# Two ring reads of an attention kernel go from VectorE to ScalarE, and the division by the row sums moves behind the cycle's maxima

## The chip, the cores and the metric

One core of one Trainium2 chip runs the kernel. The metric is the device time in microseconds (us) of one execution. The kernel before took 1689.37 us (median of 3 runs, 1688.85 to 1692.61). The engines by their short names: PE is TensorE, DVE is VectorE, ACT is ScalarE, POOL is GpSimd, SP is SyncE, which issues most DMAs.

## What is computed

Two transformer layers on x of 4 batches x 1024 tokens x 128 channels. Each has an attention with 16 heads of 8 channels, under a layer norm with modulation and added back to x through a gate. The first layer's other half is a linear layer on FP6-rounded activations, the second's a mixture of small experts. The change touches the attentions of both layers alone:

```python
attn = einsum(q, k) / sqrt(8)            # per head, 1024 x 1024
attn = where(causal_mask, -inf, attn)
attn = softmax(attn, axis=-1)
y    = einsum(attn, v)                   # then x = x + ga * y
```

The kernel does not form the softmax at once. It adds to each score the negated maximum of its row, takes the exponential, sums `probs @ [v, 1]`, and divides by the last column, which is the sum of the exponentials.

## The kernel before, in words

**Quads and cycles.** Four heads of one batch are a quad. There are 8 phases (4 batches in each layer) of 4 quads, so 32 quads (`QUADS`), and each quad takes 9 cycles (`NU`). The loop `for cycle in range(FIRST, LAST)` is written out by hand on every engine, in the same order, and semaphores join the engines. In each cycle PE computes the scores of 4 heads on 512 columns (`scores`, L1361 to L1373) into three banks of PSUM, ACT takes their exponentials (`exp`, L1115), POOL clears what lies above the diagonal (`clear`, L877), and PE weighs the values with the probabilities of the cycle before (`weigh`, L1375).

**The maxima run ahead.** For a quad that comes 13 cycles later (`LEAD`), PE forms the plain scores in two jobs of a cycle (`form_two`, L1334, with the triangular mask of `mask`, L1308, where the diagonal lies in the job), and DVE takes the negated maxima of each (`maximum`, L950, two reductions over 128 x 1024 or their equal). In a quad's last cycle of these, cycle 4, DVE splits the maxima into three bf16 parts (`split_max`, L962). In cycle 6 PE turns them (`turn_max`, L1344), DVE copies the turned maxima out of PSUM (`copy_max`, L979), and ACT issues two DMAs that put them into the operands (`store_max`, L1129), after the first exponential of cycle 7.

**The outputs.** ACT copies the sums of a quad out of their bank (`copy_out`, L1123), the second half in cycle 1 of the next quad. In cycle 2 (`OUT_CYCLE`) PE turns them with eight 128 x 128 transposes (`turn_out`, L1352). DVE takes the reciprocal of the 32 sums of each row (L992) and multiplies 256 values by them from PSUM into `Y` (L999; both in `divide`, L987). In the first layer POOL then multiplies `Y` with the gate and adds it to `X` (`add_output`, L884), in cycle 3; in the second layer PE turns `Y` later (`turn_y`, L1462).

**The ring.** The other four banks of PSUM are a ring of two places of two banks. Every job that is not scores or weighing goes through it, in the order of `ring_jobs` (L385): projections, turns of the linear layer, `max`, `out`, and the two forms of the cycle at its end. PE may write job J only when the reader of job J - 2 is done:

```python
def free(job):
    if job >= 2:
        by_act, count = READ[job - 2]
        pe.wait_ge(ring_act if by_act else ring_dve, count)
```

`BY_ACT` (L417) lists the kinds of job that ACT reads; `ring_act` and `ring_dve` count the reads of the two engines. `form_two` waits for both places before its first product, and where it has masks, puts those of the first form ahead of the second wait. So in cycle 2 the second form waits for the reader of `out`, and in cycle 6 for the reader of `max`.

**Order on the engines.** DVE's cycle starts with `copy_max` (cycle 6) or `divide` (cycle 2), then come the two maxima of the cycle, and then pieces of the norm, of the rotary embedding and of the linear layer (L1062 to L1111). ACT's cycle starts with its ring reads, then the four exponentials with `copy_out` and `store_max` between them, then norms and splits of the projections (L1253 to L1299). PE's cycle starts with projections and turns, then two heads' scores, `form_two`, two heads' scores and `weigh` (L1481 to L1520). Operands of a quad come by DMA from SP, from products that a phase's projection has stored; the first form of a quad is in cycle 5 and waits for them.

Of the kernel before, what the change touches and what calls it, by code (L numbers as in the profile page):

```python
# [22 lines left out]
P = 128  # L23
# [7 lines left out]
QH = 4  # L31
# [382 lines left out]
        yield "form", ahead, 2 * pair + 1  # L414


BY_ACT = ("x", "q", "k", "v", "linear_turn", "linear", "y_turn", "y")  # L417
JOB, READ = {}, []
for _cycle in range(FIRST, LAST):
    for _key in ring_jobs(_cycle):  # L420
# [104 lines left out]
def blocks(nc, d, k):  # L525
# [10 lines left out]
    with ExitStack() as ctx:  # L536
# [57 lines left out]
        summed = sem("a_summed")  # L594
        out_ready = sem("a_out")
        rcp = sem("a_rcp")

        e_turned = sem("e_turned")
        e_taken = sem("e_taken")
# [68 lines left out]
        with nc.Block() as block:  # L668
# [89 lines left out]
            def _(pool):  # L758
# [125 lines left out]
                def add_output(quad):  # L884
                    s, g = quad // NG, quad % NG
                    chans = slice(g * QH * DH, (g + 1) * QH * DH)
                    if quad == 0:
                        pool.wait_ge(k.mod_in, 16 * MOD_LOADS)
                    pool.wait_ge(ring_dve, read_count("out", quad))
                    y = Y[s % 2][:, :, chans]  # L890
                    x = k.X[:, s * TB:(s + 1) * TB, chans]
                    nc.gpsimd.tensor_tensor(y, y, bcast(k.mod_t[:, s, 0, chans], 1, TB), ALU.mult).then_inc(gated, 1)
                    pool.wait_ge(gated, quad + 1)
                    nc.gpsimd.tensor_tensor(x, x, y, ALU.add).then_inc(x_added, 1)
# [52 lines left out]
            def _(dve):  # L947
# [28 lines left out]
                    nc.vector.tensor_tensor(max_parts[:, :, 2, :], left[:, :, :], max_parts[:, :, 1, :],  # L976
                                            ALU.subtract).then_inc(parts_ready, 1)

                def copy_max(quad):  # L979
                    job = JOB["max", quad]  # L980
                    dve.wait_ge(ring_full, job + 1)
                    if quad:
                        dve.wait_ge(max_in, 2 * 16 * quad)
                    nc.vector.tensor_copy(max_t[:, :], ring(job, 0)[0:MAXROWS, 0:P // 2]
                                          .bitcast(BF16)).then_inc(ring_dve, 1)

                def divide(quad):  # L987
                    s, g = quad // NG, quad % NG
                    job = JOB["out", quad]
                    view = ring_pair(job).rearrange("p b (n h c) -> p (b n) h c", h=QH, c=32)  # L990
                    dve.wait_ge(ring_full, job + 1)
                    nc.vector.reciprocal(recip[:, quad % 2, :, :], view[:, :, :, DH]).then_inc(rcp, 1)  # L992
                    if 2 <= s < B + 2 and g == 0:
                        dve.wait_ge(x_added, NG * (s - 1))
                    if s >= B + 2 and g == 0:
                        dve.wait_ge(ring_full, JOB["y_turn", s - B - 2, CHUNKS - 1] + 1)
                    dve.wait_ge(rcp, quad + 1)
                    dst = Y[s % 2][:, :, g * QH * DH:(g + 1) * QH * DH]
                    nc.vector.tensor_tensor(dst.rearrange("p n (h c) -> p n h c", c=DH), view[:, :, :, 0:DH],  # L999
                                            bcast(recip[:, quad % 2, :, :], 3, DH), ALU.mult).then_inc(ring_dve, 1)  # L1000

                def rotate(s, u, w):
                    n = CHUNKS * (s - B) + u
# [57 lines left out]

                for cycle in range(FIRST, LAST):  # L1062
                    quad, c = cycle // NU, cycle % NU
                    if c == TURN_CYCLE and -1 <= quad < QUADS - 1:
                        copy_max(quad + 1)
                    if c == OUT_CYCLE and 1 <= quad <= QUADS:
                        divide(quad - 1)
                    ahead, pair = (cycle + LEAD) // NU, (cycle + LEAD) % NU
                    if 0 <= ahead < QUADS:
                        maximum(ahead, 2 * pair)  # L1070
                        maximum(ahead, 2 * pair + 1)
                        if pair == NU - 1:
                            split_max(ahead)
                    for s, u, step in project_steps(cycle):
                        if step == S_STATS and u == 0:
                            if rope(s):
# [37 lines left out]
            def _(act):  # L1114
# [8 lines left out]
                def copy_out(quad, half):  # L1123
# [2 lines left out]
                        act.wait_ge(ring_full, JOB["out", quad - 1] + 1)  # L1126
                    nc.scalar.activation(out_sb[:, half * CH:(half + 1) * CH], out_ps, ACT.Copy).then_inc(out_ready, 1)  # L1127

                def store_max(quad):  # L1129
                    act.wait_ge(ring_dve, read_count("max", quad))  # L1130
                    for parity in range(2):
                        dst = qop[quad % OPS][max_rows(parity), parity * (QH // 2):(parity + 1) * (QH // 2), :]
                        half = MAXROWS // 2
                        act.dma_start(dst.rearrange("a i (t q) -> a (i t) q", q=P),
                                      max_t[parity * half:(parity + 1) * half, :]).then_inc(max_in, 16)
# [117 lines left out]
                for cycle in range(FIRST, LAST):  # L1253
# [15 lines left out]
                    for b, u, step in out_steps(cycle):  # L1269
                        if step == O_TURN:  # L1270
                            y_turned(b, u)
                        if step == O_MUL:
                            y_update(b, u)
                    if cycle == -LEAD:
                        take_turned()
                        act.wait_ge(op_clear, OPS * (QH + QH // 2))
# [25 lines left out]
            def _(pe):  # L1302
# [158 lines left out]

                def turn_y(b, u):  # L1462
                    job = JOB["y_turn", b, u]
                    pe.wait_ge(ring_dve, read_count("out", NG * (B + b + 1) - 1))
                    free(job)
                    for n in range(R):
                        last = nc.tensor.transpose(ring(job, 0)[:, n * P:(n + 1) * P], Y[(B + b) % 2][:, R * u + n, :],
# [809 lines left out]
```

## Time and profile before

| | us |
|---|---|
| median of 3 runs | 1689.37 (1688.85 to 1692.61) |
| profiled execution, its own time | 1686.99 |
| its span, from the first to the last instruction | 1685.2 |
| stretch with the attentions, 159 to 1207 us, busy: PE | 928.67 of 1048.00 |
| the same stretch, DVE / ACT / POOL | 779.14 / 727.55 / 422.89 |
| mean granted TensorE clock of the span | 0.889 |

A row of the timeline gives the start, the duration, the engine, the line of the code, the operation, what is written and read, and in brackets the engine's idle time before it with what ended it. A row of the groups by line gives the busy time, the mean duration of one instruction, and after the bar the idle time before them by its causes. Idle time of one engine costs nothing unless the others wait for what it does next.

### The profile page before, as it was taken

To read this page: it belongs to the slowest core of one execution; us is meant where nothing else is said; L and a number is where in the kernel's file an instruction comes from. 1 tells how busy PE (TensorE), PEld (TensorE's weight loads), DVE (VectorE), ACT (ScalarE), POOL (GpSimd) and SP (SyncE) were. 2 spreads that over 40 slices of the span, in tenths; PEclk is the share of its full clock that TensorE was granted. 3 is DMA by queue.
4 is the path that set the end of the run, shared out by engine and by line. 5 is a ranking of instruction groups with operands and counts; after the bars stand their busy time and mean duration, and the time that the engine had idled before them with its cause. 6 is when DMAs were issued, how large, how long until landed. Compare 5 with 4: busy or idle time off the path is not lost. (4 is left out here: it accounts for less than half of the span.)

```text
span 1685.2 us, 44961 instructions
## 1 busy us (share of the span) xinstructions
PE 1340.6 (80%) x18054; PEld 655.5 (39%) x18054; DVE 1290.8 (77%) x4158; ACT 922.1 (55%) x1702; POOL 511.8 (30%) x955
## 2 busy tenths in 40 slices
PE   5568998888888888888889989999653766777667
PEld 3323333333333323333333333333222664555656
DVE  1277786886787778678777867775289999999996
ACT  2127677667766665766676767767542223332223
POOL 3314234444553554454343333223300000000000
PEclk9559999999999989999999999999976667787668
DMA  6432212201410221131022122110000000000000
GB/s 155 136 118 94 79 58 86 86 30 66 133 32 30 86 86 43 42 122 52 30 86 92 53 86 86 46 42 2 1 1 1 3 11 10 10 3 10 11 10 15
DMA packets 76461, 90.16 MB, mean 53 GB/s; under 512 B 9165, under 2 KB 56598, under 8 KB 75806
## 3 DMA queue, kind: packets, MB, share of 16 engines
q1 hardware_dynamic: 71786, 84.86, 15.9%
q8 instruction: 143, 2.34, 0.6%
q10 hardware_dynamic: 4468, 2.43, 0.5%
q14 instruction: 64, 0.52, 0.1%
HBM read 46.62 MB, written 39.86 MB: 51 GB/s over the span
## 5 line engine op out<-in xcount | busy, mean ns | idle before, releaser
L1120 ACT ACTIVATE probs<-psum 128x512 f32<-128x512 f32 x1152 | 621.8, 596 | 282.0 <-PE psum L1370 279.1
L957 DVE TENSOR_REDUCE neg_two<-psum 128x2 f32<-128x1024 f32 (+3 forms) x480 | 495.6, 1078 | 164.7 <-PE psum L1327 164.0
L1370 PE MATMUL psum<-qop,kop 112*128 112x512 bf16 (+7 forms) x1536 | 358.3, 334 | 12.2 <-ACT probs L1120 11.8
L880 POOL TENSOR_SCALAR_AFFINE_SELECT probs<-probs 128x256 f32<-128x256 f32 (+1 forms) x640 | 228.1, 363 | 380.6 <-ACT probs L1120 366.9
L1390 PE MATMUL psum<-probs,vop 128*32 128x512 f32 (+3 forms) x3072 | 314.9, 505 | 4.1 <-ACT out_sb L1127 3.5
L957 DVE TENSOR_REDUCE neg_max<-psum 128x2 f32<-128x768 f32 (+3 forms) x224 | 194.1, 915 | 101.6 <-PE psum L1327 101.1
L1327 PE MATMUL psum<-kop,qop 48*128 48x512 bf16 (+3 forms) x1536 | 182.4, 337 | 39.5 <-DVE Y L999 17.6
L1370 PEld LDWEIGHTS psum<-qop,kop 112*128 112x128 bf16 (+1 forms) x1536 | 108.6, 98 | 240.0 <-ACT probs L1120 159.4
L2176 PE MATMUL psum<-x_wts,x_hot_a 64*64 64x16 f16 x7168 | 99.5, 194 | 105.5 <-issue 87.4
L1315 PE MATMUL psum<-mask_a,ident 128*128 128x128 bf16 x1024 | 107.2, 225 | 82.9 <-DVE neg_two L957 41.0
L2176 PEld LDWEIGHTS psum<-x_wts,x_hot_a 64*64 64x64 f16 x7168 | 93.9, 144 | 113.6 <-issue 93.8
L1315 PEld LDWEIGHTS psum<-mask_a,ident 128*128 128x128 bf16 x1024 | 69.8, 99 | 163.1 <-DVE neg_two L957 66.2
L1390 PEld LDWEIGHTS psum<-probs,vop 128*32 128x32 f32 x3072 | 72.5, 109 | 150.7 <-issue 104.7
L1327 PEld LDWEIGHTS psum<-kop,qop 48*128 48x128 bf16 x1536 | 53.0, 95 | 104.7 <-DVE neg_two L957 30.1
L1922 DVE FIND_INDEX8 x_ids<-x_top,x_sim 128x8 uint16<-128x32 f32 x512 | 82.7, 185 | 0.0
L1803 POOL TENSOR_TENSOR X<-X,x_yg 128x512 f32<-128x512 f32 x7 | 13.2, 1880 | 202.1 <-DVE x_yg L1994 202.1
L2137 PE MATMUL psum<-h_t,key_in_t 128*64 128x256 f32 x512 | 61.7, 387 | 6.2 <-ACT x_gel L1832 6.2
L2215 PE MATMUL psum<-key_out,x_gel 64*128 64x128 f32 x1024 | 61.9, 281 | 2.7 <-DVE x_gel L2010 2.7
L1791 POOL TENSOR_TENSOR x_prob<-x_expd,x_total 128x256 f32<-128x256 f32 x8 | 6.8, 844 | 187.7 <-DVE x_total L1976 187.7
L2215 PEld LDWEIGHTS psum<-key_out,x_gel 64*128 64x128 f32 x1024 | 60.4, 195 | 3.5 <-DVE x_gel L2010 2.8
L992 DVE RECIPROCAL recip<-psum 128x32 f32<-128x32 f32 x32 | 11.5, 358 | 60.6 <-PE psum L1357 60.6
L791 POOL TENSOR_TENSOR p_both<-p_both,p_parts 128x512 f32<-128x512 f32 x32 | 36.9, 1156 | 56.4 <-ACT p_parts L1202 56.4
(234 smaller groups left out, 1638.8 us busy)
## 6 DMA issues: line engine op xcount, KB each, us to landing
q_products<-p_parts SPq DMA_DIRECT2D x28, 384.0 KB, 3.3
k_products<-p_parts SPq DMA_DIRECT2D x28, 384.0 KB, 3.7
qop<-q_products SPq DMA_DIRECT2D x64, 144.0 KB
kop<-k_products SPq DMA_DIRECT2D x62, 144.0 KB
qop<-q_products SPq DMA_DIRECT2D x64, 96.0 KB
kop<-k_products SPq DMA_DIRECT2D x62, 96.0 KB
q_products<-p_parts SPq DMA_DIRECT2D x14, 256.0 KB, 3.4
k_products<-p_parts SPq DMA_DIRECT2D x14, 256.0 KB, 3.7
```

Of the source, the lines that this page charges most:

```text
L791: nc.gpsimd.tensor_tensor(x, x, parts[w][:, 0, :], ALU.subtract).then_inc(rest_ready, 1)
L880: nc.gpsimd.affine_select(out=block_of, in_=block_of, compare_op=ALU.is_ge, fill=0.0, base=0, pattern=[[0, block_of.shape[1]], [1, P]], ch ...
L957: ins = nc.vector.tensor_reduce(dst, ring_pair(job)[:, :, at:at + len(pairs) * w] .rearrange("p b (i k) -> p b i k", k=w), AX.X, ALU.max, ...
L1120: nc.scalar.activation(probs[:, n % PBUF, :], score[n % SCORES], ACT.Exp, scale=float(DH) ** -0.5).then_inc(exped, 1)
L1315: nc.tensor.matmul(ring(job, parity)[:, x:x + P], k.ident16[:, :], k.mask_a[:, :], start=first, stop=False, skip_group_check=True)
L1327: last = nc.tensor.matmul(ring(job, parity)[:, at + n * w:at + (n + 1) * w], q[product_rows(h), place(h), t * P:(t + 1) * P], key[product_ ...
L1370: last = nc.tensor.matmul(score[n % SCORES][:, at:at + wide], kop[quad % OPS][rows, place(h), key * P:(key + 1) * P], qop[quad % OPS][rows ...
L1390: last = nc.tensor.matmul(out_ps[32 * h:32 * h + 32, x:x + wide], vop[quad % 2][:, key, h, :], probs[:, n % PBUF, at:at + wide], start=(ke ...
L1922: ins = nc.vector.max_index(out=ids[:, side, l, :], in_max=top[:, side, l, :], in_values=sim[w % 2][:, n, side, h, :])
L2137: ins = nc.tensor.matmul(act_bank(use)[q * EA:(q + 1) * EA, i * COLS:(i + 1) * COLS], k.key_in_t[:, DOT_ROWS * m + i, :], tokens[:, q, :, ...
L2176: ins = nc.tensor.matmul(sum_bank(w, 2 * pair + j)[q * EA:(q + 1) * EA, s * EB:(s + 1) * EB], hot_a[rows, col // NEAR, :, col % NEAR], wts ...
L2215: ins = nc.tensor.matmul(k.bank[bank][:, j * C:(j + 1) * C], gel[w % 2][half, b, j * P:(j + 1) * P], k.key_out[half, b, :], start=(b == 0) ...
```

## The change

ACT reads the jobs `max` and `out`. `take_max` is the copy of the turned maxima; `take_out` copies the 32 sums per row into `recip` and the 256 values into `Y`, both undivided. Both stand behind ACT's other ring reads and ahead of the cycle's exponentials. On DVE `copy_max` is gone, and `divide` works on SBUF alone: it waits for ACT's read, takes the reciprocal of `recip` in place, multiplies `Y` in place, and stands behind the two maxima of cycle 2 (and ahead of that cycle's norm, rotary and linear pieces). A new semaphore, `y_ready`, tells POOL and PE that `Y` is divided, where they waited for DVE's ring count before. The two waits that kept `Y` from being written too early go over to ACT with the write; ACT also waits until `recip` of two quads before has been used.

```diff
-BY_ACT = ("x", "q", "k", "v", "linear_turn", "linear", "y_turn", "y")
+BY_ACT = ("x", "q", "k", "v", "linear_turn", "linear", "y_turn", "y", "max", "out")
...
+        y_ready = sem("a_y_ready")
...
-                    pool.wait_ge(ring_dve, read_count("out", quad))
+                    pool.wait_ge(y_ready, quad + 1)
...
-                def copy_max(quad):
-                    job = JOB["max", quad]
-                    dve.wait_ge(ring_full, job + 1)
-                    if quad:
-                        dve.wait_ge(max_in, 2 * 16 * quad)
-                    nc.vector.tensor_copy(max_t[:, :], ring(job, 0)[0:MAXROWS, 0:P // 2]
-                                          .bitcast(BF16)).then_inc(ring_dve, 1)
-
                 def divide(quad):
                     s, g = quad // NG, quad % NG
-                    job = JOB["out", quad]
-                    view = ring_pair(job).rearrange("p b (n h c) -> p (b n) h c", h=QH, c=32)
-                    dve.wait_ge(ring_full, job + 1)
-                    nc.vector.reciprocal(recip[:, quad % 2, :, :], view[:, :, :, DH]).then_inc(rcp, 1)
-                    if 2 <= s < B + 2 and g == 0:
-                        dve.wait_ge(x_added, NG * (s - 1))
-                    if s >= B + 2 and g == 0:
-                        dve.wait_ge(ring_full, JOB["y_turn", s - B - 2, CHUNKS - 1] + 1)
+                    dve.wait_ge(ring_act, read_count("out", quad))
+                    over = recip[:, quad % 2, :, :]
+                    nc.vector.reciprocal(over, over).then_inc(rcp, 1)
                     dve.wait_ge(rcp, quad + 1)
-                    dst = Y[s % 2][:, :, g * QH * DH:(g + 1) * QH * DH]
-                    nc.vector.tensor_tensor(dst.rearrange("p n (h c) -> p n h c", c=DH), view[:, :, :, 0:DH],
-                                            bcast(recip[:, quad % 2, :, :], 3, DH), ALU.mult).then_inc(ring_dve, 1)
+                    mine = Y[s % 2][:, :, g * QH * DH:(g + 1) * QH * DH].rearrange("p n (h c) -> p n h c", c=DH)
+                    nc.vector.tensor_tensor(mine, mine, bcast(over, 3, DH), ALU.mult).then_inc(y_ready, 1)
...
-                    if c == TURN_CYCLE and -1 <= quad < QUADS - 1:
-                        copy_max(quad + 1)
-                    if c == OUT_CYCLE and 1 <= quad <= QUADS:
-                        divide(quad - 1)
                     ahead, pair = (cycle + LEAD) // NU, (cycle + LEAD) % NU
                     if 0 <= ahead < QUADS:
                         maximum(ahead, 2 * pair)
                         maximum(ahead, 2 * pair + 1)
                         if pair == NU - 1:
                             split_max(ahead)
+                    if c == OUT_CYCLE and 1 <= quad <= QUADS:
+                        divide(quad - 1)
...
+                def take_max(quad):
+                    job = JOB["max", quad]
+                    act.wait_ge(ring_full, job + 1)
+                    if quad:
+                        act.wait_ge(max_in, 2 * 16 * quad)
+                    nc.scalar.activation(max_t[:, :], ring(job, 0)[0:MAXROWS, 0:P // 2].bitcast(BF16),
+                                         ACT.Copy).then_inc(ring_act, 1)
+
+                def take_output(view, quad, at):
+                    s, g = quad // NG, quad % NG
+                    nc.scalar.activation(recip[:, quad % 2, at, :], view[:, :, :, DH], ACT.Copy)
+                    dst = Y[s % 2][:, at, g * QH * DH:(g + 1) * QH * DH]
+                    nc.scalar.activation(dst.rearrange("p n (h c) -> p n h c", c=DH), view[:, :, :, 0:DH],
+                                         ACT.Copy).then_inc(ring_act, 1)
+
+                def take_out(quad):
+                    s, g = quad // NG, quad % NG
+                    job = JOB["out", quad]
+                    act.wait_ge(ring_full, job + 1)
+                    if quad >= 2:
+                        act.wait_ge(y_ready, quad - 1)
+                    if 2 <= s < B + 2 and g == 0:
+                        act.wait_ge(x_added, NG * (s - 1))
+                    if s >= B + 2 and g == 0:
+                        act.wait_ge(ring_full, JOB["y_turn", s - B - 2, CHUNKS - 1] + 1)
+                    take_output(ring_pair(job).rearrange("p b (n h c) -> p (b n) h c", h=QH, c=32), quad, slice(0, TB))
...
                 def store_max(quad):
-                    act.wait_ge(ring_dve, read_count("max", quad))
+                    act.wait_ge(ring_act, read_count("max", quad))
...
+                    if c == TURN_CYCLE and -1 <= quad < QUADS - 1:
+                        take_max(quad + 1)
+                    if c == OUT_CYCLE and 1 <= quad <= QUADS:
+                        take_out(quad - 1)
                     if cycle == -LEAD:
                         take_turned()
...
                 def turn_y(b, u):
                     job = JOB["y_turn", b, u]
-                    pe.wait_ge(ring_dve, read_count("out", NG * (B + b + 1) - 1))
+                    pe.wait_ge(y_ready, NG * (B + b + 1))
```

## Rows read from the trace of the kernel before

**Rows 1.** Busy us (instructions) of PE, PEld, DVE, ACT, POOL in the attention stretch; clock, DMA.

```profile
159.00:1207.00 1048.00, 928.67 (x7454) 358.56 (x7451) 779.14 (x1142) 727.55 (x1373) 422.89 (x827) 0.99 0.19 63
```

**Rows 2.** The line's view of the multiplication L999: who waited for it, us, times.

```profile
  PE psum L1327: 17.6, 30
```

**Rows 3.** The timeline of a quad with attention work alone, cycles 2 to 4.

```profile
188.08 1.09 PE L1357 MATMUL psum<-ident,out_sb 128*128 128x128 f32 x8
...
189.21 0.36 DVE L992 RECIPROCAL recip<-psum 128x32 f32<-128x32 f32 x1 [0.42 <-PE psum L1357]
189.43 1.08 ACT L1120 ACTIVATE probs<-psum 128x512 f32<-128x512 f32 x2 [1.37 <-PE psum L1370]
189.60 0.42 DVE L999 TENSOR_TENSOR Y<-psum,recip 128x256 f32<-128x256 f32 x1
...
190.17 0.61 PE L1327 MATMUL psum<-kop,qop 48*128 48x512 bf16 x4 [0.56 <-DVE Y L999]
190.60 2.36 DVE L957 TENSOR_REDUCE neg_two<-psum 128x2 f32<-128x1024 f32 x2 [0.58 <-PE psum L1327]
...
193.53 2.36 DVE L957 TENSOR_REDUCE neg_two<-psum 128x2 f32<-128x1024 f32 x2 [0.57 <-PE psum L1327]
...
195.95 0.29 PE L1315 MATMUL psum<-mask_a,ident 128*128 128x128 bf16 x2 [0.47 <-DVE neg_two L957]
```

**Rows 4.** Groups by line, whole span: the operations nearest to the new ones.

```profile
L1854 ACT ACTIVATE x_e<-psum 128x256 f16<-128x256 f32 x8 | 3.1, 383 | 87.5 <-PE psum L2150 87.5
L1976 DVE RECIPROCAL x_total<-x_total 128x32 f32<-128x32 f32 x8 | 2.8, 353 | 0.3
L1937 DVE TENSOR_TENSOR x_diff<-x_best 128x256 f32<-128x256 f32 x8 | 3.4, 425 | 0.3
...
L1150 ACT ACTIVATE mod_c<-psum 128x4 f32<-128x4 f32 x6 | 0.5, 202 | 0.0
```

**Rows 5.** The timeline, DVE's first maxima of cycle 3 in three quads with other work.

```profile
394.88 2.36 DVE L957 TENSOR_REDUCE neg_two<-psum 128x2 f32<-128x1024 f32 x2 [1.34 <-PE psum L1327]
...
575.93 2.36 DVE L957 TENSOR_REDUCE neg_two<-psum 128x2 f32<-128x1024 f32 x2 [1.40 <-PE psum L1327]
...
903.98 2.36 DVE L957 TENSOR_REDUCE neg_two<-psum 128x2 f32<-128x1024 f32 x2 [1.66 <-PE psum L1327]
```

**Rows 6.** The timeline where POOL works on a projection in cycle 3.

```profile
290.63 1.15 POOL L791 TENSOR_TENSOR p_both<-p_both,p_parts 128x512 f32<-128x512 f32 x1
...
291.50 2.36 DVE L957 TENSOR_REDUCE neg_two<-psum 128x2 f32<-128x1024 f32 x2 [0.58 <-PE psum L1327]
```

**Rows 7.** The timeline of DVE where the linear layer's maxima lie in cycle 2.

```profile
322.59 0.68 DVE L1021 TENSOR_REDUCE l_amax<-l_val 128x16 f32<-128x512 f32 x1
323.32 2.36 DVE L957 TENSOR_REDUCE neg_two<-psum 128x2 f32<-128x1024 f32 x2
325.59 0.17 DVE L1027 TENSOR_SCALAR l_scale<-l_amax 128x16 f32<-128x16 f32 x1
```

**Rows 8.** The timeline where the linear layer's scaling lies in cycle 2.

```profile
357.10 1.26 POOL L838 TENSOR_TENSOR X<-X,l_update 128x512 f32<-128x512 f32 x1
...
357.30 1.09 DVE L1027 TENSOR_SCALAR l_scale<-l_amax 128x16 f32<-128x16 f32 x1
...
359.63 2.36 DVE L957 TENSOR_REDUCE neg_two<-psum 128x2 f32<-128x1024 f32 x2
...
360.91 0.29 PE L1315 MATMUL psum<-mask_a,ident 128*128 128x128 bf16 x2 [1.12 <-DVE neg_two L957]
```

**Rows 9.** Groups by line of the stretch 159 to 1207 us: the masks.

```profile
L1315 PE MATMUL psum<-mask_a,ident 128*128 128x128 bf16 x932 | 94.9, 220 | 61.4 <-DVE neg_two L957 29.9 <-DVE neg_max L957 6.9 <-DMA kop<-k_products 5.9
```

**Rows 10.** The copy L984: who waited for it (us, times), and one such place in the timeline.

```profile
  PE psum L1315: 5.7, 12
...
302.27 0.29 PE L1315 MATMUL psum<-mask_a,ident 128*128 128x128 bf16 x2 [0.64 <-DVE max_t L984]
...
302.93 1.23 DVE L957 TENSOR_REDUCE neg_max<-psum 128x4 f32<-128x1024 f32 x1 [0.71 <-PE psum L1327]
```

## The prediction

> **What bounds the kernel now.** I read the busy time by stage first. In the attention stretch PE is busy 929 of 1048 us, DVE 779, ACT 728, at a granted clock of 0.99 [rows 1]. PE is nearest to the bound; the stretch's length is set by PE's work plus what PE waits for. Then I asked who waits for the two reads that move. For L999 it is PE's second form of cycle 2, in all thirty quads that have one: 17.6 us, 0.59 each [rows 2]. For the copy of the maxima it is PE's mask in twelve quads, 5.7 us [rows 10].
>
> Then I followed one quad in time [rows 3]. The eight transposes start at 188.08 and end at 189.17; I call this end E. DVE takes the reciprocal from E + 0.04 and multiplies until E + 0.85; PE's forms start at E + 1.00, 0.56 late, so PE's scores had ended at E + 0.44. ACT starts an exponential at E + 0.26 after 1.37 us of idleness. DVE's first maxima start 0.43 behind the forms and take 2.36. Then DVE waits 0.57 for the forms of cycle 3, and in cycle 4 PE waits 0.47 for DVE. So from cycle 2 to cycle 4 DVE and PE hand work to each other in a closed chain, in which DVE has 0.57 us of slack and PE none. That slack decides what the division costs in its new place.
>
> **The change, part by part.** The profiled execution took 1686.99 us, 2.38 below the median of 1689.37; the sum is made against 1686.99 and its difference put on the median.
>
> *ScalarE's read of the outputs.* Two instructions: 128 x 32 and 128 x 256 from PSUM. The nearest rows are 202 ns for 128 x 4 (six of them in 0.5 us, so about 60 ns apart) and 383 ns for 128 x 256 [rows 4]; between them lie 0.72 ns per element. So the first keeps the engine for some 60 + 28 x 0.72 = 80 ns, and the second ends 0.08 + 0.38 = 0.47 after the first's start. Bounds: 0.40 below, hardly more than the 383 alone; 0.65 above, both durations (222 and 383) end to end and rounded up. I take 0.47, since DVE's strided read of the same sums in L992 (0.36, [rows 3]) cost no more than the compact one of L1976 (353 ns, [rows 4]). DVE started at E + 0.04; ACT has one more wait behind the ring's, so I take E + 0.10 (estimate). The read ends at E + 0.57, and with the 0.15 that PE took after L999, forms start at **E + 0.73 in place of E + 1.00: -0.27 us per quad**. What hides the two instructions on ACT is its idleness before the exponentials, 1.37 us [rows 3]; these start at E + 0.57 in place of E + 0.26, but the next scores come only behind the forms (0.61, [rows 3]), so ACT is through the first two by then. With that cover gone, 0.3 per quad would come back.
>
> *The division behind the maxima.* In SBUF the reciprocal is 353 ns and a 128 x 256 product of two operands 425 [rows 4]; with two handovers of 0.03, as between L992 and L999 [rows 3], it is about **0.85 us** between DVE's maxima of cycles 2 and 3. Below this nothing speaks for less than 0.75; above stands a hold by POOL, treated next. What cycle 3 gains is then -0.27 + max(0, 0.85 - slack), and it was read in each of the thirty places:
>
> 1. Six quads where cycle 3 waits for a projection's input (slack 1.34) and four where it waits for its products (1.40 and more) [rows 5]: the division is hidden. 10 x -0.27 = -2.7.
> 2. Three quads behind an output projection (slack 1.66) [rows 5]: hidden too. But PE waits for operand DMAs, 5.9 us in four places, in cycle 5 [rows 9]; two of the three lie in front of such a wait, which takes their gain. I count one: -0.3.
> 3. Six quads with attention alone, slack 0.57 to 0.58 [rows 3]: -0.27 + 0.85 - 0.58 = 0.
> 4. Three quads in which POOL works on L791 from 290.63 to 291.78 and DVE's maxima of cycle 3 came at 291.50 [rows 6]. The maxima of cycle 2 end at 290.92 (291.50 less the idle 0.58), then at 290.65; the reciprocal ends at 291.04. I let the product wait for L791's end, then 291.51, so it ends at 291.94: 3 x +0.44 = +1.3.
> 5. Four quads where DVE takes the linear layer's maxima in the slack (0.68 us, and DVE goes on without idleness) [rows 7]: the 0.85 comes in full, +0.58. Two of the four lie in front of the DMA waits [rows 9] and lose it again: +1.2.
> 6. Four quads with the linear layer's scaling. There L1027, 0.17 us long elsewhere [rows 7], took 1.09 beside POOL's L838 (357.10 to 358.36) [rows 8]. The product would now be what waits for L838 (which then ends at 358.09); it ends at 358.52 and L1027 0.20 behind it, at 358.72 in place of 358.39, so the maxima start 0.33 later than 359.63. PE waits for them [rows 8]: 4 x +0.33 = +1.3.
>
> For the places of points 4 and 6 the rows show L1027 ending 0.03 behind L838 [rows 8], so a wait for POOL's instruction is what I charge. If the product goes free instead, point 4 costs nothing and point 6 gains 0.27 each, and the sum is 1.3 + 4 x 0.60 = 3.7 us lower. The Trainium skill, page "SBUF — State Buffer", section "Who interferes with whom", speaks against the change here: a VectorE instruction with two SBUF inputs and a GpSimd instruction that reads SBUF exclude each other, and the later one blocks until the first is done. L999 had one input in PSUM, the new product has both in SBUF. By the rule the charge of points 4 and 6 is right, though L1027, on which the rows show a hold, has one tensor input only.
>
> *The maxima through ScalarE.* 128 columns from PSUM, by the same rows some 0.29 us (202 + 124 x 0.72 ns), where ACT waits for scores anyway. DVE loses an instruction. In twelve quads DVE comes to the copy only after other work, and PE's second mask waits, 0.64 in the one shown; behind it DVE itself waits 0.71 for the forms [rows 10], so PE's gain is passed on: **-5.7**. In the others the mask of the first form, which waits for the maxima themselves, covers it: nothing. If ACT were late there, up to 5.7 would come back. The DMAs of `store_max` leave from the same slot on ACT in cycle 7; no queue moves.
>
> *Waits that move.* ACT's waits for `y_ready` two quads back and for `x_added` have ended more than a quad earlier. Behind `take_out` on ACT stand the exponentials, and PE's weighing for them. POOL's `add_output` can start at E + 4.37 in place of E + 0.85, and behind it stand splits of projections and modulations; none of the waits of PE in [rows 2, 9, 10] is laid to them, so nothing.
>
> *The end.* Quad 31's turn has no forms behind it: its exponentials start some 0.3 later, +0.3. The last quad's read, 0.57, comes ahead of the division on the path to the output projection: +0.55.
>
> **Sum:** -2.7 - 0.3 + 0 + 1.3 + 1.2 + 1.3 - 5.7 + 0.85 = **-4.05 us**: 1682.9 for the profiled execution, **1685.3** for the median, -0.24%. The gain is the copy of the maxima; the outputs nearly cancel.
>
> **The rivals.**
>
> - *ScalarE's strided reads are dear (slower).* From a read of 0.75 on, the forms come later than before. If each costs what an exponential over 512 columns does, 1.08 for two [rows 3], forms start at E + 1.33, +0.33 in place of -0.27; in 26 quads (all but the four in front of DMA waits) that is 15.6 us over the forecast, 1700.9. The kernel is over 0.2% slower from that point on (7.4 us over the forecast, 0.28 in each of 26). For: no row reads PSUM with a stride on ACT. Against: L992 beside L1976. Chance 0.13.
> - *The twelve mask waits stay in another form.* DVE's bank statistics and roundings still lie between the maxima of cycles 5 and 6; if PE's gain ends in a wait for DVE one cycle later, the 5.7 are gone: 1691.0, the same within what is measurable. For: DVE's neg_two is PE's largest wait [rows 9]. Against: the 0.71 of DVE's slack. Chance 0.17.
> - *POOL holds the product everywhere.* In the plain quads POOL's clears of cycle 2 end shortly before DVE's division begins. If each such product meets a hold like that of L1027 beside L838, 1.09 - 0.17 = 0.9 us [rows 7, 8], the six plain quads cost 5.4 more: 1690.7. For: the hold in [rows 8]. Against: the clears shift with PE, as DVE's maxima do. Chance 0.07. The rule of the page named above gives the same, if one of these clears still runs.
> - *Less contention.* PE and DVE shift against POOL and the product goes free in points 4 and 6 (3.7 lower): 1681.6. For: L1027 met L838 by 0.2 us only [rows 8]. Against: L791 covers the whole product. Chance 0.08.
> - *Nothing arrives.* Other waits, the operand DMAs above all, take the gain: 1689.4. Chance 0.03.
>
> **How the numbers follow.** The forecast has 0.52, the rivals 0.48. About 0.2% (3.4 us, so 1686.0 to 1692.7) is what a measurement of this kernel tells from no change. The forecast's own bounds are the read (0.40 to 0.65: -1.8 to +4.7 over 26 quads) and the division (0.75 to 1.0 in the 15 quads where it shows: -1.5 to +2.3), so 0.40 of its 0.52 lies below 1686.0 and 0.12 in the band. With the same spread about each rival: dear reads 0.03 same and 0.10 slower; the mask waits 0.04 faster, 0.10 same, 0.03 slower; POOL everywhere 0.04 same, 0.03 slower; less contention 0.08 faster; nothing 0.03 same. Faster 0.40 + 0.04 + 0.08 = 0.52, same 0.12 + 0.03 + 0.10 + 0.04 + 0.03 = 0.32, slower 0.16. The range, 1680.0 to 1692.5, leaves out the slower ends (0.16) and a little of the best case.
>
> **What would show it.** Right: PE's wait in cycle 2 names ACT's `Y` with 0.25 to 0.35 in place of 0.56; the mask's wait for `max_t` is gone; the maxima of cycle 3 in plain quads start without idle time behind the product, at E + 4.3 to 4.4 as before. Wrong: a `take_out` longer than 0.8 us; a product longer than 0.5 us in plain quads; new waits of PE for DVE in cycles 6 to 8 as large as the 5.7 that went.

## The result, and the profile after

| | before | after |
|---|---|---|
| median of the timed runs, us | 1690.42 (1688.85 to 1692.61, 4 runs) | 1675.02 (1672.16 to 1677.95, 4 runs) |
| ratio, 95% interval | | 0.9908 [0.9884, 0.9932] |
| profiled execution: time, span, us | 1686.99, 1685.2 | 1673.01, 1671.3 |
| first form of quad 0 to DVE's last maximum (quad 30, cycle 4) | 1052.25 | 1041.38 |
| from there to the first transpose of the experts' input | 54.73 | 55.45 |
| from there to the end | 464.45 | 460.51 |

The kernel is 0.9% faster, 15.4 us where 4.05 were forecast: the direction was right, the time lies below the range. Of the 14.0 us between the two profiled spans, the attention gives 10.9, the way to the experts costs 0.7, and 3.9 come from the experts, in which the change touches nothing.

The attention stretch of the changed kernel, in the view of windows (us, then the busy time of PE, PEld, DVE, ACT and POOL with their instructions, the granted clock, the DMA share and GB/s):

```profile
159.00:1207.00 1048.00, 932.90 (x7488) 361.96 (x7486) 771.90 (x1129) 747.60 (x1472) 428.23 (x830) 0.98 0.20 63
```

Beside [rows 1], ACT has 20 us more in the same window and DVE 7 less; of the 99 more instructions on ACT 94 are the new reads (32, 32 and 30 in this window). PE is still the engine nearest to the bound.

The groups by line of the changed kernel (busy us, mean ns, then the idle time before it and what ended it):

```profile
L1343 PE MATMUL psum<-kop,qop 48*128 48x512 bf16 (+3 forms) x1536 | 183.3, 338 | 30.7 <-DVE neg_two L958 9.8 <-ACT Y L1126 7.8 <-ACT p_both L1202 4.4
...
L987 DVE TENSOR_TENSOR Y<-Y,recip 128x256 f32<-128x256 f32 x32 | 16.7, 522 | 1.1
...
L1126 ACT ACTIVATE Y<-psum 128x256 f32<-128x256 f32 x32 | 12.1, 380 | 0.0
...
L1119 ACT ACTIVATE max_t<-psum 96x128 bf16<-96x128 bf16 x32 | 8.6, 270 | 48.3 <-PE psum L1364 48.1
...
L1124 ACT ACTIVATE recip<-psum 128x32 f32<-128x32 f32 x32 | 6.2, 194 | 17.9 <-PE psum L1373 17.9
```

The 17.6 us that PE's forms waited for L999 [rows 2] are 7.8 us for ACT's L1126. No instruction waits for `max_t` on L1119 any more, where [rows 10] had 5.7. ACT's strided reads are cheap, 194 and 380 ns. The product's mean of 522 ns hides two sorts, 424 to 426 ns and, in seven of 32 places, 779 to 903.

One quad with attention alone, in the timeline of the changed kernel, answers to [rows 3]:

```profile
189.12 1.09 PE L1373 MATMUL psum<-ident,out_sb 128*128 128x128 f32 x8
...
190.24 0.20 ACT L1124 ACTIVATE recip<-psum 128x32 f32<-128x32 f32 x1 [1.15 <-PE psum L1373]
190.34 0.38 ACT L1126 ACTIVATE Y<-psum 128x256 f32<-128x256 f32 x1
...
190.86 0.61 PE L1343 MATMUL psum<-kop,qop 48*128 48x512 bf16 x4 [0.21 <-ACT Y L1126]
...
191.29 2.36 DVE L958 TENSOR_REDUCE neg_two<-psum 128x2 f32<-128x1024 f32 x2 [1.46 <-PE psum L1343]
...
193.56 0.34 DVE L984 RECIPROCAL recip<-recip 128x32 f32<-128x32 f32 x1
...
193.94 0.43 DVE L987 TENSOR_TENSOR Y<-Y,recip 128x256 f32<-128x256 f32 x1
194.28 2.35 DVE L958 TENSOR_REDUCE neg_two<-psum 128x2 f32<-128x1024 f32 x2
```

E, the end of the eight transposes, is 190.21. ACT starts at E + 0.03 and ends at E + 0.51; the forms start at E + 0.65, against E + 1.00 before. Now look at the joints on DVE: the reciprocal starts 0.09 before the maxima end (193.65), and the next maxima start 0.09 before the product ends (194.37); between the two lies 0.04. So the division puts only 0.63 us between the maxima (193.65 to 194.28), against a slack of 0.57 [rows 3]. The 0.35 won at cycle 2 is 0.30 after cycle 3.

### The profile page after: what moved, and what is told of

The parts are those of the page before. It is cut to its first block and busy times, and to the rows that moved or that the text cites. A ratio compares the mean times of both kernels' runs of the same rounds, so it can differ in the third digit from the quotient of the medians.

```text
span 1671.3 us, 45058 instructions
## 1 busy us (share of the span) xinstructions
PE 1339.1 (80%) x18054; PEld 653.5 (39%) x18054; DVE 1279.2 (77%) x4126; ACT 939.9 (56%) x1798; POOL 513.5 (31%) x955
## 5 line engine op out<-in xcount | busy, mean ns | idle before, releaser
L881 POOL TENSOR_SCALAR_AFFINE_SELECT probs<-probs 128x256 f32<-128x256 f32 (+1 forms) x640 | 229.2, 365 | 367.8 <-ACT probs L1105 354.4
L1202 ACT ACTIVATE p_both<-psum 128x1024 f32<-128x1024 f32 x24 | 24.6, 1023 | 52.9 <-PE psum L1449 52.9
```

What stands on the lines that cost most here:

```text
L881: nc.gpsimd.affine_select(out=block_of, in_=block_of, compare_op=ALU.is_ge, fill=0.0, base=0, pattern=[[0, block_of.shape[1]], [1, P]], ch ...
```

## The experiments

All runs below stand beside the kernel before on the same chip: 17 runs of it with a median of 1689.21 for the first four, 23 with 1688.57 for the next four, 9 with 1690.89 for the last three.

For every profile the time at which each cycle's first form starts was read from the trace, and a quad's duration is the difference between its cycle 0 and the next one's. This table is worked out from them: us against the kernel before, each quad taken from profiles in which the granted clock behaved alike.

| quad, its other work | maxima alone | outputs alone | change | division ahead | division in cycle 0 |
|---|---|---|---|---|---|
| 2, attention alone [rows 3] | 0.00 | -0.30 | -0.31 | -0.18 | -0.36 |
| 8, projection input [rows 5] | 0.00 | -0.17 | -0.17 | -0.17 | -0.17 |
| 21, projection products [rows 5] | -0.01 | -0.38 | -0.39 | -0.37 | -0.38 |
| 9, as in [rows 6] | -0.74 | +0.06 | -0.69 | -0.97 | -1.16 |
| 10, as in [rows 7] | -0.51 | +0.35 | none alike | -0.67 | -0.86 |
| 7, as in [rows 8] | -0.56 (cycles 5 to 7) | 0.00 | -0.58 | -0.99 | -1.01 |

### The two parts alone, the change again, and another place

The maxima alone (the list and the call; the definitions move with it):

```diff
-BY_ACT = (..., "y_turn", "y")
+BY_ACT = (..., "y_turn", "y", "max")
-                        copy_max(quad + 1)      # VectorE
+                        take_max(quad + 1)      # ScalarE
```

> The kernel before with one part of the change: ScalarE takes the turned maxima, VectorE still divides out of PSUM at the start of cycle 2. Theory (the gain in the attention is the sum of two parts, about -6.9 us from the mask waits for max_t and about -4 us from the outputs; the 3.9 us less in the experts are scatter between executions): 6 to 7.5 us under the kernel before. Rival (the experts' part is faster because of the maxima's move): 10 to 11 us under it, with the stretch from the experts' input to the end at 460 to 461 us. The prediction's own term: 5.7 us.

Measured: 1679.86 (6 runs), ratio 0.9937 [0.9915, 0.9959], so 7 to 14 us. The experts took 462.99. The theory's 6 to 7.5 lies at the near edge; the rival's sign, 460 to 461 in the experts, isn't there. The place of [rows 10] in the timelines of both kernels shows what PE gains. The first masks and the forms, before:

```profile
301.24 0.40 PE L1315 MATMUL psum<-mask_a,ident 128*128 128x128 bf16 x4 [0.44 <-DVE neg_max L957]
...
302.49 0.61 PE L1327 MATMUL psum<-kop,qop 48*128 48x256 bf16 x6
```

and with the maxima on ScalarE:

```profile
300.55 0.27 ACT L1124 ACTIVATE max_t<-psum 96x128 bf16<-96x128 bf16 x1 [0.68 <-PE psum L1348]
...
301.39 0.51 PE L1315 MATMUL psum<-mask_a,ident 128*128 128x128 bf16 x6 [0.44 <-DVE neg_max L957]
...
301.83 0.61 PE L1327 MATMUL psum<-kop,qop 48*128 48x256 bf16 x6
...
302.33 2.36 DVE L957 TENSOR_REDUCE neg_max<-psum 128x4 f32<-128x1024 f32 x2 [0.22 <-PE psum L1327]
```

The six masks now run as one group of 0.51 us. Before, four took 0.40 and two another 0.29 behind the wait of 0.64, so 1.25 us lay between the first mask and the forms; now it is 0.44. DVE's maxima come 0.74 earlier in quads 5 and 9 of this run, 0.51 in 10, 0.56 in 7 and 11, and 0.09 in 12, 16, 20 and 24, which had no wait of PE's. Each kind has four quads (5, 9, 13 and 17 are the first kind). Taking those read for all four of their kind, this is 4 x (0.74 + 0.51 + 0.56 + 0.09) = **7.6 us**.

The outputs alone (against the changed kernel, the list and the call again):

```diff
-BY_ACT = (..., "y_turn", "y", "max", "out")
+BY_ACT = (..., "y_turn", "y", "out")
-                        take_max(quad + 1)      # ScalarE
+                        copy_max(quad + 1)      # VectorE
```

> The change without the maxima: ScalarE takes the turned outputs, VectorE divides in SBUF behind the maxima of cycle 2, and copies the maxima itself as before. Theory (the read lets the forms start 0.35 us earlier and the division costs 0.63 us behind the maxima, not 0.85): 3.5 to 5 us under the kernel before. The prediction's own sum for this part: 1.65 us over it. Rival (the outputs carry the experts' 3.9 us too): 7.5 to 9 us under it.

Measured: 1688.40 (12 runs), ratio 0.9999 [0.9986, 1.0012]: no difference. The theory's 3.5 to 5 and the rival's 7.5 to 9 missed; the prediction's 1.65 over lies inside this interval (2.4 under to 2.0 over). Yet in the quads without a fall of the clock the read wins the theory's 0.35 and the division costs its 0.63 in quad 2 (the table). The mean granted clock of its twelve runs is 0.881 (0.878 to 0.885), that of the 17 runs of the kernel before beside them 0.886 (0.883 to 0.891). In its profile the attention has 47.8 us at half clock (0.50 granted, counted from quad 1 on), in the first one of the kernel before 27.3. That made the falls of the clock a theory of their own, tested below.

> The changed kernel itself, once more, for the scatter between executions. Theory (the experts' part, in which no instruction differs, varied by chance): the stretch from the experts' input to the end takes 463 to 466 us in this profile, and the median is 11 to 12 us under the kernel before. Rival (the experts' part is faster with the change): 460 to 461 us again, and the median 14 to 16 us under it.

Measured: 1678.11 (6 runs, 1674.44 to 1680.34), ratio 0.9930 [0.9910, 0.9951], and 464.03 us from the experts' input to the end: as the theory said. The attention gained 11.7 us.

The division ahead of the maxima of cycle 2:

```diff
                 for cycle in range(FIRST, LAST):
...
+                    if c == OUT_CYCLE and 1 <= quad <= QUADS:
+                        divide(quad - 1)
...
                         maximum(ahead, 2 * pair + 1)
...
-                    if c == OUT_CYCLE and 1 <= quad <= QUADS:
-                        divide(quad - 1)
```

> The changed kernel with the division ahead of the maxima of cycle 2 instead of behind them; the rest as changed. Theory (the division belongs in VectorE's slack of 0.57 us ahead of cycle 3; ahead of the maxima it stands in the closed chain of VectorE and TensorE): the maxima of cycle 2 start 0.3 to 0.4 us later than in the changed kernel, at E + 1.4, as in the kernel before; the time is 3 to 5 us over the changed kernel, about that of the maxima alone. Rival (the place of the division does not matter, only that ScalarE frees the ring sooner): within 1 us of the changed kernel.

Measured: 1671.93 (6 runs), ratio 0.9899 [0.9870, 0.9928]. The theory fell: this is no slower than the change, rather 3 to 6 us faster by the medians, though its runs (1665.57 to 1680.15) overlap with the changed kernel's. The timeline of the same kind of quad:

```profile
189.84 0.35 DVE L984 RECIPROCAL recip<-recip 128x32 f32<-128x32 f32 x1 [0.92 <-ACT Y L1126]
189.95 0.61 PE L1343 MATMUL psum<-kop,qop 48*128 48x512 bf16 x4 [0.21 <-ACT Y L1126]
190.22 0.43 DVE L987 TENSOR_TENSOR Y<-Y,recip 128x256 f32<-128x256 f32 x1
190.56 2.35 DVE L958 TENSOR_REDUCE neg_two<-psum 128x2 f32<-128x1024 f32 x2
```

Ahead of the maxima the division runs while PE makes the forms, and most of that time DVE would idle. It costs 0.13 against the change in quads with attention alone and saves 0.3 to 0.4 in quads 7 and 9, whose slack behind the maxima the linear layer and POOL had taken. Its products took 424 to 426 ns, all 32: out of the way of POOL's long instructions. POOL's short clears (L881) do meet them here. The 31 that began while a product ran took 547 to 617 ns, against a median of 408 for the others over 128 x 256, and ended 0.26 to 0.27 behind the product: the later instruction was held, not the product.

### Where the division costs nothing, and the prices

The division of a quad put off to the quad after next, behind the maxima of cycle 0, where DVE waits 0.77 us or more for the forms of cycle 1 in every quad:

```diff
-                    if c == OUT_CYCLE and 1 <= quad <= QUADS:
-                        divide(quad - 1)
+                    if c == 0 and 2 <= quad < QUADS:
+                        divide(quad - 2)
+                    if c == OUT_CYCLE and quad == QUADS:
+                        divide(quad - 2)
+                        divide(quad - 1)
...
-                    if c == ADD_CYCLE and 1 <= quad <= B * NG:
-                        add_output(quad - 1)
+                    if c == ADD_CYCLE and 2 <= quad <= B * NG + 1:
+                        add_output(quad - 2)
```

> The changed kernel with the division of a quad put off to VectorE's idle time behind the maxima of cycle 0 of the quad after next; GpSimd adds the output one quad later. Theory (the quads of the changed kernel give back 0.05 to 0.70 us because the division lies where VectorE has attention's maxima or the linear layer's work waiting): the 0.35 us of cycle 2 stay whole through cycle 8 in quads 2, 5, 7 and 9, and the time is 4 to 7 us under the changed kernel, 1669 to 1672. Rival (what was given back only moves to another wait, or to more falls of the granted clock): within 2 us of the changed kernel, 1675 to 1678.

Measured: 1668.43 (4 runs, 1664.86 to 1671.21), ratio 0.9872 [0.9848, 0.9895], just under the theory's 1669 to 1672. The 0.35 stays whole, as the theory said (-0.36 in quad 2, -0.35 through cycle 5 in quad 5, then -1.09 with the maxima). DVE's maxima of cycle 1 in the timeline, before:

```profile
186.43 2.36 DVE L957 TENSOR_REDUCE neg_two<-psum 128x2 f32<-128x1024 f32 x2 [0.89 <-PE psum L1327]
```

and with the division in cycle 0, here also those of cycle 3:

```profile
185.40 0.34 DVE L984 RECIPROCAL recip<-recip 128x32 f32<-128x32 f32 x1
...
185.78 0.42 DVE L987 TENSOR_TENSOR Y<-Y,recip 128x256 f32<-128x256 f32 x1
...
186.38 2.36 DVE L958 TENSOR_REDUCE neg_two<-psum 128x2 f32<-128x1024 f32 x2 [0.18 <-PE psum L1346]
...
193.14 2.36 DVE L958 TENSOR_REDUCE neg_two<-psum 128x2 f32<-128x1024 f32 x2 [0.58 <-PE psum L1346]
```

The division takes its time out of DVE's wait for cycle 1, 0.89 before and 0.18 now, and the slack ahead of cycle 3 is 0.58 again, as in [rows 3]. The same kernel a second time:

> The division put off to cycle 0, once more, to narrow its interval. Theory: a median of 1666 to 1671, 5 us or more under the changed kernel's 1675 to 1678, every quad without a fall as in its first profile. Rival (its lead was scatter): 1672 or more.

Measured: 1668.80 (5 runs, 1664.46 to 1670.58), ratio 0.9868 [0.9840, 0.9895]. **This version beats both kernels**: it is 1.3% under the kernel before, and all nine runs lie below all ten of the changed kernel (1672.16 to 1680.34).

The same place for the division with VectorE's copy of the maxima (the diff above on the outputs alone):

> The outputs alone on ScalarE, with the division put off to cycle 0; VectorE copies the maxima as before. Theory (in the run of the outputs alone the gain of about 3.5 us in undisturbed quads was eaten by falls of the granted clock, 47.8 us at half clock in place of 27.3 in the attention; they follow TensorE's idleness in the quads of the linear layer, which the division there lengthens): the mean clock of the runs is back at 0.884 to 0.888 and the time 7 to 11 us under the kernel before. Rival (the falls come with the copy of the maxima or with ScalarE's read itself): a clock of 0.880 to 0.882 again and 2 to 5 us under the kernel before.

Measured: 1678.94 (6 runs), ratio 0.9949 [0.9930, 0.9967], 9.6 us under the kernel before, inside the theory's 7 to 11. The mean clock came back only to 0.883, short of its 0.884 to 0.888, and the attention's half-clock time to 34.1 us.

The read and the division made dearer:

```diff
                     nc.scalar.activation(dst..., view[:, :, :, 0:DH],
-                                         ACT.Copy).then_inc(ring_act, 1)
+                                         ACT.Copy).then_inc(once, 1)
+                    act.wait_ge(once, quad + 1)
+                    nc.scalar.activation(dst..., view[:, :, :, 0:DH],
+                                         ACT.Copy).then_inc(ring_act, 1)
```

> The changed kernel with ScalarE's read of the sums done twice, the second behind the first, so that the ring comes free later. Theory (the read stands on TensorE's path: every 0.1 us of it is 0.1 us of the forms of cycle 2): the forms of cycle 2 start 0.45 to 0.65 us later than in the changed kernel in every quad, and the time is 9 to 14 us over it. Rival (what follows waits for other things anyway): under 4 us over it.

Measured: 1687.18 (10 runs), ratio 0.9999 [0.9985, 1.0014], 9.1 us over the changed kernel's 1678.11. The forms of cycle 2 start 0.42 us later in quads 2, 5, 7, 8, 9 and 12 alike, a little under the expected 0.45.

```diff
-                    nc.vector.reciprocal(over, over).then_inc(rcp, 1)
-                    dve.wait_ge(rcp, quad + 1)
+                    for turn in range(3):
+                        nc.vector.reciprocal(over, over).then_inc(rcp, 1)
+                        dve.wait_ge(rcp, 3 * quad + turn + 1)
```

> The changed kernel with the reciprocal taken three times in place (the third gives the same as the first), some 0.75 us more of VectorE behind the maxima of cycle 2. Theory (the division costs what it exceeds the slack ahead of cycle 3 by): the maxima of cycle 3 come 0.7 to 0.8 us later than in the changed kernel in quads 2 and 5, 0 to 0.1 in quads 8 and 12, and the time is 9 to 15 us over the changed kernel. Rival (most quads have slack left): under 5 us over it.

Measured: 1688.93 (10 runs), ratio 1.0005 [0.9983, 1.0026], 10.8 us over. Against the change, the maxima of cycle 3 come 0.78 us later in quad 2 and 0.07 in 8 and 12, as expected. In quad 5 it is 0.35 where 0.7 to 0.8 were expected: the product comes after POOL's instruction there and is no longer held (none took over 537 ns). So each added reciprocal costs 0.39 where no slack is left. With 0.78 more the division takes 1.41, which is just the 0.07 more than the slack of 1.34 in [rows 5].

### What differs between executions

> The kernel before itself, a second profile. Theory (between executions of one kernel only the falls of the granted clock, the DMA waits and the experts' part differ): quads without a fall take the same time to 0.05 us as in the first profile, the falls lie in other places and last 20 to 35 us in all, and the stretch from the experts' input to the end takes 459 to 465 us. Rival (the experts' part is slower in the kernel before): 464 us or more again.

Measured: one profile of 1686.53 us. The experts took **459.22**, with the code that took 464.45 in the first. Quads without a fall agree to 0.04 us from quad 1 on; quad 0 took 0.75 more, and quads 18 and 22, in which PE waits for operand DMAs, -1.22 and +0.18. The falls lasted 47.8 us in place of 27.3, more than expected. The view of windows around one of them, in quad 5, in this profile:

```profile
298.40:301.80 3.40, 2.00 (x19) 0.60 (x13) 3.03 (x9) 1.66 (x4) 0.00 (x0) 1.00 0.94 313
301.80:305.20 3.40, 3.40 (x17) 0.54 (x16) 2.81 (x8) 1.09 (x2) 0.00 (x0) 0.50 0.00 0
```

and the same work in the first profile, 0.76 us later in its span:

```profile
299.16:302.56 3.40, 2.00 (x19) 0.61 (x13) 3.02 (x9) 1.65 (x4) 0.00 (x0) 1.00 0.94 312
302.56:305.96 3.40, 3.35 (x26) 0.92 (x26) 2.97 (x9) 2.05 (x4) 0.00 (x0) 1.00 0.00 0
```

PE had idled for 1.4 us in both, 0.64 of it at the wait of [rows 10]. In the second profile the clock then went from 2.4 to 1.2 GHz (0.50 granted), and PE ran 17 instructions in 3.4 us; in the first it stayed at 2.4, and PE ran 26. The quad with the fall took 1.16 us longer. In the lengthened division two quads with attention alone had a fall too, behind PE's longer wait for the maxima: 2.06 and 2.13 us instead of the 0.48 of quad 2.

> The outputs alone on ScalarE, a second profile. Theory (the lower clock of this version is its own, since its twelve runs had 0.878 to 0.885): 38 us or more at half clock in the attention again, and the undisturbed quads as in the first. Rival (the first profile had it by chance): 20 to 34 us, as in the other versions.

Measured: one profile of 1683.78 us, 34.1 us at half clock: the theory's 38 or more missed. The undisturbed quads agree with the first to 0.04. So a single profile's falls are a draw from a wide spread (27.3 and 47.8 in two profiles of the kernel before, 47.8 and 34.1 here), and that the outputs alone bring more falls rests on the mean clock of the twelve runs only.

## Why the prediction was wrong

**The sum.** Undisturbed, the outputs give -2.4 for point 1 (ten projection quads), -0.35 for point 2 (quad 30), -1.9 for point 3 (quads 2, 3, 23, 27, 28, 29), +0.1 for point 4 (quads 1, 5 and 9), +1.4 for point 5 (four quads, from 10), 0.0 for point 6 (four, from 7 and 11) and +0.6 at the end: **-2.5**, against +1.65 forecast. The maxima give -7.6 against -5.7. Together this is -10.1 in place of -4.05; quads 22 and 26, in front of DMA waits, are left out. It is close to the 11.1 of the changed kernel's second set. That the other 4 us of the first set are the change's, no run shows: the second set lacks them, and the experts' part went from 464.45 to 459.22 without any change, and was 460.51 and 464.03 in two profiles of the changed kernel.

**The read: right, undersized.** ACT takes 0.47 to 0.48 for both instructions, as forecast, but starts at E + 0.03, not E + 0.10: the second wait costs nothing. So the forms gain 0.35 instead of 0.27, and PE's wait for `Y` is 0.21 where the forecast put 0.25 to 0.35. The second instruction starts 0.10 after the first, whose own time is 0.20. The Trainium skill, page "ScalarE: Activation LUTs", section "What ACT_TABLE_LOAD costs", says that instructions in a row on this engine overlap by about 93 ns; the trace agrees.

**Point 1: right in sum, not in place.** -2.7 forecast, -2.4 measured: -0.37 in quads 13, 17, 21 and 25, but -0.17 in 8, 12, 16 and 20 and -0.10 in 4 and 24. There ACT works on the projection's input when the outputs come; the timeline of quad 8 in the changed kernel:

```profile
387.39 1.64 ACT L1179 ACTIVATE p_xn<-X,l_shift,rstd 128x128 f32<-128x128 f32 x4
387.60 1.09 PE L1373 MATMUL psum<-ident,out_sb 128*128 128x128 f32 x8
...
388.93 0.18 ACT L1124 ACTIVATE recip<-psum 128x32 f32<-128x32 f32 x1
```

E is 388.69 and the read starts 0.24 behind it, when ACT comes free. "ACT's idleness before the exponentials" was read in one quad and taken for all.

**Points 3 to 6: the step that failed is the 0.85 us between the maxima.** It was put together from two durations and two handovers, end to end. The trace has 0.63, since DVE's instructions overlap by 0.09 at both joints. One such joint could be read in [rows 7]: L1027 starts at 325.59, and the maxima ahead of it end at 325.68. Of the 1.9 that the six plain quads gain where 0 was forecast, the shorter division gives 6 x 0.22 = 1.3, and the earlier read the rest. Point 5 charged +0.58 a quad and quad 10 shows +0.35 (-0.35 + 0.70). Points 4 and 6 charged a hold by POOL; it is there, and it is shorter than charged:

```profile
356.20 1.27 POOL L839 TENSOR_TENSOR X<-X,l_update 128x512 f32<-128x512 f32 x1
...
356.48 0.34 DVE L984 RECIPROCAL recip<-recip 128x32 f32<-128x32 f32 x1
...
356.86 0.90 DVE L987 TENSOR_TENSOR Y<-Y,recip 128x256 f32<-128x256 f32 x1
...
357.68 0.16 DVE L1014 TENSOR_SCALAR l_scale<-l_amax 128x16 f32<-128x16 f32 x1
```

The product takes 0.90 instead of 0.42 and ends 0.29 behind POOL's L839, where the forecast let it run whole behind POOL's end, 0.43. L1014, held for 1.09 before [rows 8], is 0.16 now: one hold took the other's place, as forecast, and quads 7 and 11 come out at 0.00, against +0.33. Quads 5 and 9 lose 0.13 and 0.06 in all, and quad 1 gains 0.1, against +0.44 each. By the rule of the Trainium skill's page "SBUF — State Buffer", section "Who interferes with whom", such a pair excludes each other. The trace agrees in seven products of 32, six of 851 to 903 ns and one of 779. All seven began while a POOL instruction with two operands ran, and ended 0.28 to 0.29 behind it.

**The maxima: the mechanism right, the term too small.** This is the second step that failed. The 5.7 counted what PE waited; what DVE's next maxima gain is 0.74 for 0.64 waited and 0.51 for 0.33, since the masks are no longer split in two groups, and four more quads gain 0.09. The waits did not come back elsewhere in the run with the maxima alone.

**The end** was right: +0.85 forecast, +0.6 to +0.7 in five profiles with the outputs moved and the copy on either engine. In the five others the experts' input starts another 1.4 to 2.6 us late (of which 0.8 is their own in the two with the dearer read and division). There the granted clock falls to 0.50 within 1.6 to 4.1 us of the last transposes of the outputs, ahead of products of the last output projection; in the first five it falls 7.6 to 9.0 us behind them, when these are done. From POOL's last addition to the experts' input all take 6.5 us. The first of these products in the changed kernel's first profile:

```profile
1198.83 1.16 PE L1493 MATMUL psum<-l_weight_g,l_turned 128*128 128x128 f32 x8 [0.69 <-ACT l_turned L1263]
```

and in the second one:

```profile
1197.72 2.07 PE L1493 MATMUL psum<-l_weight_g,l_turned 128*128 128x128 f32 x8 [0.69 <-ACT l_turned L1263]
```

**The rivals.** None came. Dear reads: the two take 194 and 380 ns. POOL's hold in plain quads: the products there take 424 to 426, and no clear met one there; where clears did, with the division ahead, they were what waited. Less contention: the products of points 4 and 6 are held all the same, but the two points come to +0.1 where 2.6 were charged. What was missing among them is a cheaper division and larger shifts, both ways in which the forecast's own terms could be too small; its range reached 5.3 us down, and its lower bound for the division, 0.75, still lay above the 0.63 measured.

**What stays open.** It is open why the outputs alone measured 0 (2.4 less to 2.0 more) where their undisturbed quads give -2.5. With the division in cycle 0 and VectorE's copy the same sum gives -8.6, and 9.6 us were gained (5.6 to 11.8), so there the sum holds. With both reads moved and the division in cycle 0 it gives -16.2, and 20 to 22 were gained, at a mean clock of 0.887 to 0.888 against 0.883 to 0.885 beside it. For the outputs alone the lower mean clock of the twelve runs fits in its sign. An estimate: 0.881 in place of 0.886 over 1687 us is 17 us more at half clock, and at the 1.0 to 1.7 us that a fall of 3.4 us cost, this is 5 to 8 us, more than is missing. Two profiles don't settle it. What decides between a fall and none after the same idleness was not tried.

## What to carry to other kernels

Price an instruction that is put between two others by start to start in the trace, not by its duration: here the division took 0.63 us instead of 0.85, in a place with 0.57 of slack. Read the slack of every kind of stage before choosing the place: behind the maxima of cycle 2 it was gone in the quads with linear work, ahead of them PE's forms covered most of the division, and in cycle 0 it was free everywhere, which took another 3.8 to 4.8 us off the attention (1036.8 and 1036.6 us between the marks of the first table, against 1041.4 and 1040.6). And where two profiles differ in a stage whose code is the same, run the unchanged kernel again before explaining it: here that stage alone varied by 5 us.

## What was not expected of the hardware

- DVE can start an instruction 0.09 us before the one ahead of it ends, even behind a wait that is already met (193.56 against 193.65), as ACT does (0.10). Not every joint is like that: in [rows 7] the maxima start at 323.32, 0.05 behind L1021's end.
- Strided PSUM reads on ACT cost what compact ones do: 378 ns at the median for 128 x 256, against 383 in [rows 4].
- In the attention PE's granted clock falls to half for 3.4 to 10.2 us at a time, mostly in the quads with linear work, and not in the same places in two executions; behind the same 1.4 us of PE's idleness it fell once and once not. One such fall cost 1.0 to 1.7 us in quads where an execution without it is at hand (+1.16 in quad 5 and +0.97 in quad 9 of the kernel before; 2.06 and 2.13 against 0.48 above).
